# Dense mixture of experts replaced by routed tiles in an attention and expert block

## The diff under test

The experts become sparse. Sequences form six groups (6, 6, 6, 6, 4, 4). For each sequence, a count over the tokens ahead (two small matmuls, `RK`) gives every token and choice a slot in its expert's part of `xs` in DRAM; GpSimd scatters the normalised rows, high and low halves, with 8 indirect DMAs (`SC`). At a group's end VectorE makes a table of tiles (`TAB`), each 256 rows of one expert: 31 tiles for 6 sequences, 23 for 4, 170 in all. From two steps later on tiles run in the first half of the steps, up to 6 a step, 8 from step 25 on, without limit in the tail: load rows (256 KB) and weights (512 KB), transpose (`EX`), first layer and gelu (`EU`), second layer (`ED`), store. After a group's last tile, each of its sequences is gathered back (8 indirect DMAs, `CL`), weighted and summed (`CB`) and normalised (`LNF1`, `LNF2`); the shared layer's output and the residual wait in DRAM meanwhile. Expert weights are split into halves in steps 1 to 3 and kept in DRAM.

The score passes interleave: 12 of the 32 score tiles for the maxima move between the transposed scores, in the first six units of the second half. The maxima are turned in two halves (`MC0`, `MT0`, `MC1`, `MT1`). Some work changes engine: the rope sum and the low half go from VectorE to GpSimd and the high half to ScalarE (`RC`), the copy of the shared layer's high half to ScalarE (`SH`), and the normalised rows are split before they are turned, so XT needs no subtraction. The program is unrolled as before.

```diff
-FIRST_HALF = (
-    "OT3", "D2", "D3", "AT0", "AT1", "D4", "WO0", "WO1", "D5", "LNO1", "D6", "D7", "LNO2", "D8", "LNC1", "D9",
...
-SCORES_AT = "1110011100100100000101011010011012121111211120000000000"
+GROUPS = (6, 6, 6, 6, 4, 4)
+TS = 256
+NTL = [(2 * L * n) // TS + NE - 1 for n in GROUPS]
+SLOTS_EARLY, SLOTS_LATE, LATE_FROM = 6, 8, 25
+FIRST = (
+    "OT3 A A E E AT0 AT1 E A A E WO0 WO1 E A A LNO1 E E A A LNO2 E E A A LNC1 E E A A E LNC2 E A A E XT0 E "
+    "XT1 E A A MC0 E RT S0 S1 MT0 A A S2 S3 SH0 S4 S5 SH1 A A S6 S7 SH2 V0 V1 SH3").split()
+A_IN_UNIT = {n: 2 for n in range(6)}
+BETWEEN = {0: ["GX", "DS0"], 1: ["DS1", "GATE"], 2: ["LNA1"], 3: ["CU", "RK", "LNA2"], 4: ["XA0", "XA1"],
+           5: ["POS", "OT0", "Q0"], 6: ["MC1", "Q1", "MT1"], 7: ["RC0", "SC", "Q2"], 8: ["RC1", "REP0", "TAB", "CL"],
+           9: ["OT1", "Q3", "RC2"], 10: ["RC3", "PF"], 11: ["CB"], 12: ["LNF1"], 13: ["OT2", "LNF2"]}
...
+            def load_rows(t):
...
+                row = sp.value_load(tab[0:1, g % 2, 0, t - T0[g]:t - T0[g] + 1], min_val=0, max_val=ROWS - TS)
+                sp.dma_start(xt[:, t % 2, :, :], xs[bass.ds(row, TS), :].rearrange("(p u) d -> p u d", u=2)
+                             ).then_inc(x_in[t % 2], 16)
+            def load_weights(t):
...
+                e = sp.value_load(tab[0:1, g % 2, 1, t - T0[g]:t - T0[g] + 1], min_val=0, max_val=NE)
+                sp.dma_start(wbuf[:, t % 3, :], wexp[bass.ds(e, 1)].rearrange("o p c -> p (o c)")
+                             ).then_inc(w_in[t % 3], 16)
...
+                elif item[:2] == "EU":
+                    pe.wait_ge(w_in[t % 3], 16 * (t // 3 + 1))
+                    wait_emptied(pe, s, f"EX{t}")
...
+                    for m in range(2):
+                        last = three(dst[:, m * TS:(m + 1) * TS],
+                                     [(w[:, kt * HR + m * P:kt * HR + (m + 1) * P],
+                                       w[:, ECOLS + kt * HR + m * P:ECOLS + kt * HR + (m + 1) * P],
+                                       xT[:, t % 2, 0, kt, :], xT[:, t % 2, 1, kt, :]) for kt in range(KT)])
...
+                    A(gel[:, t % 2, :], bank(s, item), ACT.Gelu, scale=1.0 / WS)
+                    A(eh_h[:, t % 2, :], bank(s, item), ACT.Gelu, scale=1.0 / WS).then_inc(done(s, item), 1)
...
+                elif item == "SC":
+                    pool.wait_ge(pos_step, s.count("c", 3, 3))
+                    pool.wait_ge(xr_lo, s.count("c", 1, 1))
+                    for k in range(2):
+                        for t in range(NT):
+                            nc.gpsimd.indirect_dma_start(
+                                out=xs, out_offset=bass.IndirectOffsetOnAxis(
+                                    ap=slots[:, c % 2, k * NT + t:k * NT + t + 1], axis=0),
+                                in_=xr[:, t, :], in_offset=None).then_inc(scat, 16)
+                elif item[:2] == "CL":
...
+                    for k in range(2 * NT):
+                        nc.gpsimd.indirect_dma_start(
+                            out=yg[:, n % 2, k, :], out_offset=None, in_=ys[GROUP_OF[n]],
+                            in_offset=bass.IndirectOffsetOnAxis(ap=places[:, n, k:k + 1], axis=0)
+                        ).then_inc(gath[n % 2], 16)
...
+                elif item[:2] == "CB":
+                    for k in range(2):
+                        for t in range(NT):
+                            last = V.scalar_tensor_tensor(shd[:, n % 2, t, :], yg[:, n % 2, k * NT + t, :],
+                                                          gates_of[:, n, k * NT + t:k * NT + t + 1],
+                                                          shd[:, n % 2, t, :], ALU.mult, ALU.add)
```

More of the change, by code:

```diff
@@ L19 @@
 MS = HS // P
-MR = HR // P
 EPS = 1e-5
@@ L31 @@
 SD0 = SB0 + KT * HS
-EU0 = SD0 + MS * D
-ED0 = EU0 + NE * KT * HR
-RW0 = ED0 + NE * MR * D
+RW0 = SD0 + MS * D
 WCOLS = RW0 + KT * NE
-NCH = 7
+NCH = 3
 CH = WCOLS // NCH
-assert CH * NCH == WCOLS and CH <= 4 * L
-NS = H * 2
+assert CH * NCH == WCOLS and CH <= 4 * L and WO0 <= CH
+EW0 = WCOLS
+ECOLS = 2 * KT * HR
+NA = H * 2
 NQ = 16
@@ new lines @@
+LO = [sum(GROUPS[:g]) for g in range(len(GROUPS))]
+HI = [lo + n - 1 for lo, n in zip(LO, GROUPS)]
+NTL = [(2 * L * n) // TS + NE - 1 for n in GROUPS]
+T0 = [sum(NTL[:g]) for g in range(len(GROUPS))]
+NTILES = sum(NTL)
+CAP = [L * n + TS for n in GROUPS]
+BASE = [sum(NE * CAP[h] for h in range(g)) for g in range(len(GROUPS))]
+SPARE = BASE[-1] + NE * CAP[-1]
+ROWS = SPARE + (NE - 1) * TS
+NTMAX = max(NTL)
+JMAX = 2 * max(GROUPS)
+GROUP_OF = [g for g, n in enumerate(GROUPS) for _ in range(n)]
+TILE_GROUP = [g for g, n in enumerate(NTL) for _ in range(n)]
@@ new lines, with number, tile_stream @@
+UNBANKED = ("SC", "SH")
+def stage_of(item):
+    if item.startswith(STAGE_A):
+        return "a"
+    return "b" if item.startswith(STAGE_B) else "c"
+def number(item):
+    return int("".join(ch for ch in item if ch.isdigit()))
+def tile_stream():
+    tiles, sums, done = {}, {}, -1
+    nxt, turned, upped, at, summed = 0, [], [], 0, 0
+    last_down = {}
+    while summed < NB:
+        tiles[at], sums[at] = [], []
+        tail = at > NB
+        for g, hi in enumerate(HI):
+            for n in range(LO[g], hi + 1):
+                if n == summed and last_down.get(g, at) < at and (tail or len(sums[at]) < 2) \
+                        and (at >= LATE_FROM or len(sums[at]) < 1):
+                    sums[at].append(n)
+                    summed += 1
+        for _ in range(10 ** 6 if tail else SLOTS_LATE if at >= LATE_FROM else SLOTS_EARLY):
+            if upped:
+                t = upped.pop()
+                tiles[at].append(f"ED{t}")
+                if t == T0[TILE_GROUP[t]] + NTL[TILE_GROUP[t]] - 1:
+                    last_down[TILE_GROUP[t]] = at
+            if turned:
+                upped.append(turned.pop())
+                tiles[at].append(f"EU{upped[-1]}")
+            if nxt < NTILES and at >= HI[TILE_GROUP[nxt]] + 2:
+                turned.append(nxt)
+                tiles[at].append(f"EX{nxt}")
+                nxt += 1
+            elif not upped and not turned:
+                break
+        at += 1
+    return tiles, sums, at
@@ L109, with __init__ @@
 class Step:
-    def __init__(self, i, at, base, per):
-        self.i, self.at, self.base, self.per = i, at, base, per
+    def __init__(self, at, tiles, sums):
+        self.at = at
         self.has = {s: 0 <= at + SHIFT[s] < NB for s in SHIFT}
[L116 to L123, removed]
+        self.plan = {}
+        self.sums = sums
+        self.program = list(self.order(tiles))
@@ new lines, in order @@
+    def order(self, tiles):
+        if self.at in (1, 2, 3):
+            tiles = [f"EW{e}" for e in range(4 * self.at - 4, min(4 * self.at, NE + 1))] + tiles
+        places = FIRST.count("E")
+        k, a = 0, 0
+        for word in FIRST:
+            if word == "E":
+                yield from (("item", t) for t in tiles[k * len(tiles) // places:(k + 1) * len(tiles) // places])
+                k += 1
+            elif word == "A":
+                if self.has["b"]:
+                    yield "A", a
+                    a += 1
+            elif self.has[stage_of(word)]:
+                yield "item", word
+        for n in range(NQ):
+            if self.has["b"]:
+                for p in range(2):
+                    if p < A_IN_UNIT.get(n, 0):
+                        yield "A", a
+                        a += 1
+                    yield "C", 2 * n + p
+                if n >= 4 and n % 4 == 0:
+                    yield "G", n // 4 - 1
+                if n >= 1:
+                    yield "W", n - 1
+            for word in BETWEEN.get(n, []):
+                if word in ("CL", "CB", "LNF1", "LNF2"):
+                    if self.at <= NB:
+                        yield from (("item", f"{word}_{m}") for m in self.sums)
+                elif word == "PF":
+                    yield "item", word
+                elif word == "TAB":
+                    if self.at - 1 in HI:
+                        yield "item", word
+                elif self.has[stage_of(word)]:
+                    yield "item", word
+        if self.has["b"]:
+            yield "W", NQ - 1
+            yield "G", 3
+        if self.has["a"]:
+            yield "item", "REP1"
+        if self.at > NB:
+            for k, m in enumerate(self.sums):
+                yield from (("item", f"CL_{c}") for c in self.sums[(k + 1 if k else 0):k + 2])
+                for word in ("CB", "LNF1", "LNF2"):
+                    yield "item", f"{word}_{m}"
@@ L125, in count, with seq @@
     def count(self, stage, per, c):
-        return self.i * per + (SHIFT[stage] * per + c)
+        return (self.at + SHIFT[stage]) * per + c
+    def seq(self, stage):
+        return self.at + SHIFT[stage]
     def first(self, stage):
         return self.at + SHIFT[stage] == 0
[L133 to L141, removed]
@@ L172, in block_program, with banked @@
```

(186 more changed lines are left out.)

937 lines of the change are left out of this document (559 added, 378 removed), and 3 rows, old and new, of the table FIRST_HALF.

## The computation

```python
x = x + layernorm(attention(layernorm(x)))           # q, k, v, rope, softmax, Wo
xf = layernorm(x).reshape(-1, 256)
shared = (silu(xf @ sw1) * (xf @ sw3)) @ sw2          # 256 -> 512 -> 256
s = sigmoid(xf @ router_w.T)
_, top = top_k(s + router_bias, 2)
gates = s[top] / (s[top].sum() + 1e-9)
comb = one_hot(top) weighted by gates                 # 8 numbers for each token, 6 of them 0
h = gelu(einsum('nd,edh->neh', xf, ew1))              # 256 -> 256, every expert
routed = einsum('ned,ne->nd', einsum('neh,ehd->ned', h, ew2), comb)
x = x + layernorm(shared + routed)
```

## The kernel as it stood

| | |
|---|---|
| time, median of 3 | 3847.5 us (3846.36 to 3847.81) |
| time of the profiled execution | 3846.28 us |
| its span | 3844.2 us |
| TensorE (PE) busy | 3654.8 us, 95% of the span |
| VectorE (DVE) busy | 2893.4 us, 75% |
| ScalarE (ACT) busy | 2318.2 us, 60% |
| GpSimd (POOL) busy | 1338.8 us, 35% |
| the chain that ended last | PE 69%, DVE 10%, ACT 9%, POOL 5% |
| DMA | 130.39 MB, mean 34 GB/s |

### One profiled run, no edit

How to read it: one execution, slowest core, us unless ns; L and a number is a source line. 1 busy time by engine, 2 the same in 40 slices (tenths; PEclk the granted TensorE clock), 3 DMA queues, 4 the chain that set the end, 5 groups by cost and what they waited for, 6 DMA issues and landing times.

```text
span 3844.2 us, 65016 instructions
## 1 busy us (share of the span) xinstructions
PE 3654.8 (95%) x24704; PEld 1744.3 (45%) x24704; DVE 2893.4 (75%) x5995; ACT 2318.2 (60%) x3528; POOL 1338.8 (35%) x1288
## 2 busy tenths in 40 slices
PE   3899999999999999999999999999999999999997
PEld 0244454444444444444444444444544444444445
DVE  7677778777778777788777787777787777787753
ACT  1566656656656656666666556666566566566664
POOL 1222444323443323443223443224443234433235
PEclk6899999999999999999999999999999999999999
DMA  3011000111010111010110010110001110101100
GB/s 109 27 34 40 26 31 27 36 40 40 21 36 23 40 40 33 24 40 23 40 40 28 29 40 23 40 40 26 32 27 35 40 40 22 36 23 40 34 18 17
DMA packets 83959, 130.39 MB, mean 34 GB/s; under 512 B 15808, under 2 KB 66112, under 8 KB 83648
## 3 DMA queue, kind: packets, MB, share of 16 engines
q1 hardware_dynamic: 82640, 119.41, 9.7%
q10 hardware_dynamic: 1008, 6.82, 0.5%
HBM read 41.24 MB, written 16.78 MB: 15 GB/s over the span
## 4 chain that ended last, share of the span: by engine, by line
PE 69%; DVE 10%; ACT 9%; POOL 5%; issue 3%; SPq 2%; DMA 2%; POOLq 0%; DVEq 0%; ACTq 0%
PE psum L371 43%; PE psum L446 10%; PE psum L417 6%; PE psum L433 6%; ACT probs L617 6%; DVE negm L977 4%; PE psum L403 4%; POOL x L697 2%; ACT tok L553 2%; POOL rstd L690 2%; SPq L325 2%; DVE st L741 2%; DMA qS<-mrows 2%; DVE tok L869 1%; DVE cT_l L851 1%
## 5 line engine op out<-in xcount | busy, mean ns | idle before, releaser
L977 DVE TENSOR_REDUCE negm<-psum 128x2 f32<-128x1024 f32 x1024 | 1224.1, 1219 | 135.3 <-PE psum L417 133.6
L617 ACT ACTIVATE probs<-psum 128x1024 f32<-128x1024 f32 x1024 | 984.7, 1025 | 206.5 <-PE psum L433 206.0
L708 POOL TENSOR_TENSOR y<-y,oT 128x512 f32<-128x512 f32 x224 | 284.0, 1268 | 1872.6 <-ACT oT L585 1868.2
L712 POOL TENSOR_TENSOR eh_l<-rope,eh_h 128x512 f16<-128x512 f32 x512 | 587.3, 1155 | 201.0 <-ACT eh_h L597 191.6
L371 PE MATMUL psum<-cT_h,w_hi 128*128 128x512 f16 x1536 | 588.3, 383 | 2.3 <-ACT eh_h L597 2.3
L371 PE MATMUL psum<-cT_l,w_hi 128*128 128x512 f16 x1536 | 582.7, 379 | 0.0
L371 PE MATMUL psum<-cT_h,w_lo 128*128 128x512 f16 x1536 | 582.7, 379 | 0.0
L371 PE MATMUL psum<-w_hi,eh_h 128*128 128x256 f16 x2048 | 561.2, 274 | 7.6 <-DVE y L890 7.6
L371 PE MATMUL psum<-w_hi,eh_l 128*128 128x256 f16 x2048 | 558.2, 273 | 0.0
L371 PE MATMUL psum<-w_lo,eh_h 128*128 128x256 f16 x2048 | 558.2, 273 | 0.0
L446 PE MATMUL psum<-probs,vaug 128*32 128x512 f32 x4096 | 545.5, 605 | 10.9 <-DVE vaug L859 9.9
(11 more groups left out here) (119 smaller groups left out, 5225.9 us busy)
## 6 DMA issues: line engine op xcount, KB each, us to landing
xin<-x_dram SPq DMA_DIRECT2D x32, 512.0 KB, 3.4
qS<-rot_h SPq DMA_DIRECT2D x256, 64.0 KB, 2.4
kS<-rot_h SPq DMA_DIRECT2D x256, 64.0 KB, 2.5
x<-x_dram SPq DMA_DIRECT2D x32, 512.0 KB, 3.2
x1old<-x SPq DMA_DIRECT2D x32, 512.0 KB, 3.6
out_dram<-y SPq DMA_DIRECT2D x32, 512.0 KB, 2.8
qS<-rot_l SPq DMA_DIRECT2D x128, 64.0 KB, 2.4
kS<-rot_l SPq DMA_DIRECT2D x128, 64.0 KB, 2.4
```

The costliest lines, as they stand in the source:

```text
L617: A(probs[:, n % 2, 2 * p:2 * p + 2, :].rearrange("p a b -> p (a b)"), pair(m), ACT.Exp, scale=SM).then_inc(exp_done, 1)
L708: TT(half, half, oT[:, k % 2, :], ALU.add).then_inc(y_added, 1)
L712: TT(eh_l[:, n, :], hid[:, n % 2, :], eh_h[:, n, :], ALU.subtract).then_inc(h_lo, 1)
L977: V.tensor_reduce(negm[:, qt, :, j], pair(n).rearrange("p (a b) -> p a b", b=L), axis=AX.X, op=ALU.max, negate=True).then_inc(scores_max, 1)
```

## On the chip

Run time went up by 27.3%.

The changed kernel takes 4893.1 us (median of 4, 4891.2 to 4906.6) against 3847.4 us: a ratio of 1.273 (95% interval 1.270 to 1.275). The forecast was 3250 us.

A forecast was written before the change was run, and what follows sets the result against it. TensorE was to bound the steps, plus waits: start 45, seven steps without tiles 595, eighteen with six tiles 1746, seven with eight 714 and tail 150 sum to 3250 us, range 3080 to 3430.

The forecast's parts named there:

- TensorE sets the time, so what leaves it counts: Steady state: TensorE, busy 112 of 115 us per sequence, bounds the time until another engine or chain of waits takes over.
- 6 to 8 us for waits: Per step, added because both score passes hand PSUM pairs between three engines at 75 to 85% load.
- 42 us of routed matmuls per step: TensorE: the dense experts' 192 matmuls of 256 columns and 96 of 512 leave, about 21 + 21 us.
- put 17 us back: TensorE: 5.3 tiles per sequence, each with matmuls of 2.7 us and transposes of 0.5 us, add 17 us.
- the other engines' mean loads: Per sequence, VectorE at 77 us and ScalarE near 68 us; no other engine was to pass TensorE's 90 us.
- the rival: Indirect DMAs and loads, in order on GpSimd and SyncE, hold steps at 115 us, plus tail: 3950 us; slower 0.06.
- the DMAs' price: GpSimd: 16 indirect DMAs of unshown cost come, while 16 subtractions of 1.16 us leave.
- The tail: End of the kernel: 23 tiles and the last sums, with little to hide them, 150 us.

## Review

### Why the prediction was wrong

A step is the time of one sequence in the pipeline. Its second half runs from the first to the last of the 32 exponentials of the attention; its first half is the rest, in the kernel before with all the score maxima, which VectorE takes.

**The step that failed: "TensorE sets the time, so what leaves it counts", with 6 to 8 us for waits.** The prediction took 42 us of routed matmuls per step out of a TensorE that was busy for 112 of 115 us, put 17 us back, held the 90 us against the other engines' mean loads (77 and 68 us), and added 6 to 8 us for waits: steps of 85 to 102 us. The loads came nearly so (VectorE 71 us, ScalarE 54 us and with six tiles 70 us per step, TensorE 101 us with six tiles at its lower clock). The conclusion and the term for waits failed: TensorE stood idle for 34 of the 123 us of a step without tiles and for 31 of 132 us with six. Steps took 120 to 133 us without tiles, 130 to 132 us with six, 141 to 147 us with six and a gathered sequence, and 146 to 168 us in the last seven, against 116 us before. Two slips of the working change little: twelve matmuls in 1.42 us are 0.118 us each and not 0.11, so 45 us leave and 18 us come; and the rival's own terms, 45 + 32 x 115 + 150, give 3875 us and not 3950.

**Main cause: the step is two phases in a row, each with another engine close behind TensorE, and the new order made the second phase longer by more than the first became shorter.** In the kernel before, VectorE worked 62.6 of the 72 us of the first half (32 maxima tiles among the items): 87%, hidden in its mean of 89 of 115 us. So at most some 10 us stood between TensorE and the next bound. With two thirds of the routed products taken away in the unchanged order, 28 us of TensorE work per step by the prediction's prices, the step went from 116 to 110 us and the kernel from 3847 to 3632.8 us; VectorE was then busy for 60.9 of the 66.2 us of the first half, and its maxima made 42.9% of the chain that ended last there, against 4.7% before. In the second half, where only two of the 32 routed items stood, there was next to nothing to gain (44.3 to 43.5 us). A mean over both phases had promised 25 us.

**The new order ate this and more, before any routed work.** Without scatter, tiles and gather the changed kernel took 3956.4 us: first halves 703 us shorter than before, second halves 836 us longer.
- *Interleaving*, 157 us net without the routed part and 162 us with it, each by the run that put the maxima back. Uses of the two PSUM pairs alternate, so with maxima and exponentials in turn each pass has one pair. In the first half, four maxima run back to back; in the units of the second half, each waits for TensorE to refill its pair, which waits for VectorE. VectorE's timeline of the kernel after (start, duration, idle time before):

```profile
666.38 4.61 DVE L1401 TENSOR_REDUCE negm<-psum 128x2 f32<-128x1024 f32 x4
...
721.68 1.23 DVE L1401 TENSOR_REDUCE negm<-psum 128x2 f32<-128x1024 f32 x1 [0.49 <-PE psum L676]
723.61 1.23 DVE L1401 TENSOR_REDUCE negm<-psum 128x2 f32<-128x1024 f32 x1 [0.71 <-PE psum L676]
```

  That is 1.15 us apiece against 1.93 us from start to start, and VectorE's gates and norms stand between the tiles, in front of the exponentials as well. No run separates the single pair from these items.
- *The rope on three engines*, 112 us in the kernel without routed part and interleaving: with it back on VectorE, second halves lost 139 us and first halves gained 35 us. VectorE was relieved in a half where it was not the bound (busy for 36.6 of 73.6 us).
- The rest of the 836 us, some 213 us, is not isolated: with interleaving and rope undone, second halves are still 47 us without and 52 us or more with a finished sequence in the step, against 44 us. That sequence's final norm lies there in the queues. This kernel, without any routed work, takes 3686.8 us, and so still more than the 3250 us forecast with it.

**The routed work was not hidden: 937 us more** (4893 - 3956), 353 us in first halves, 302 us in second halves, 282 us in the tail.
- *Scatters and gathers* hold GpSimd for 1.25 to 1.27 us each from start to start, 16 for a sequence, and nothing behind them in its queue moves. GpSimd's timeline of the kernel after in a step without tiles (the last two of eight scatters, then the rope), and ScalarE's:

```profile
750.97 0.96 POOL L1066 DMA_INDIRECT xs<-xr,slots  x1 [0.30 <-issue]
752.24 0.96 POOL L1066 DMA_INDIRECT xs<-xr,slots  x1 [0.30 <-issue]
753.22 1.27 POOL L1043 TENSOR_TENSOR rope<-rope 128x512 f32<-128x512 f32 x1
```

```profile
754.52 0.63 ACT L911 ACTIVATE rot_h<-rope 128x512 f16<-128x512 f32 x1 [4.59 <-POOL rope L1043]
755.06 1.92 ACT L944 ACTIVATE probs<-psum 128x1024 f32<-128x1024 f32 x2
```

  ScalarE stands 4.59 us in front of a rope copy, and its exponentials behind that. Putting the DMAs behind the rope gained nothing in all (4887.5 us): steps without a gather became some 5 us shorter, those with one some 5 us longer, since ScalarE then waited for the gathered sequence's norm (530 us over the run, 214 us before) with TensorE's next input behind it. The prediction called the DMAs' price unshown and gave them no term but a rival of 3950 us, in which they and the loads hold each step at 115 us. The DMAs do hold the steps, but they are not the main cause: every step between the first and the last took longer than that, and without any indirect DMA they still took 114 to 126 us. The loads hold little: TensorE waited 49 us for a tile's rows and 4 us for its weights in the whole run.
- *Six tiles* lengthen a first half by 9 us (49.0 to 58.2 us), under the 19 us that the prediction has for their TensorE work (17 us for 5.3 tiles): the tiles themselves cost less than forecast.
- *The tail* was put at 150 us and took 384 us behind the last exponential. The last sequence's own work, its scatter and the gathers of two earlier sequences take 107 us (the kernel before has a tail of 107 us too). Then 23 tiles take 135 us: they come one every 5.2 to 6.9 us, as each waits for its gelu and its low half (the chain that ended last is there on TensorE for 78 us, on GpSimd for 27 and on ScalarE for 23), and the slower ones run at a granted clock of 0.73, the others at 0.95. Then eight sequences are gathered with 64 indirect DMAs, with nothing but GpSimd's part of the final norms and sums between them: from 4749 us to the end 142 us. VectorE's next sum, after a wait through all the tiles, and the first and last starts of those DMAs in GpSimd's timeline:

```profile
4762.30 3.38 DVE L1377 SCALAR_TENSOR_TENSOR shd<-yg,gates_of,shd 128x256 f32<-128x256 f32 x8 [157.94 <-DMA yg<-ys,places]
```

```profile
4749.08 1.01 POOL L1077 DMA_INDIRECT yg<-ys,places  x1 [0.16 <-issue]
...
4867.08 0.95 POOL L1077 DMA_INDIRECT yg<-ys,places  x1 [0.30 <-issue]
```

**Not the main cause: the clock.** It fell from a mean of 0.987 to 0.808, and in a second half to 0.74, which looks like a culprit. With TensorE filled by useless matmuls the clock there rose to 0.95; the half went from 74 to 70 us and the kernel from 4893 to 4974 us. That run adds work too, so the chain that ended last is the better witness: in this half of 73.6 us it is on TensorE for 27 us, on VectorE for 21 us and on GpSimd for 11 us; in the kernel before, on TensorE for 36 of 44.3 us and on VectorE and GpSimd not at all. What was added is VectorE and GpSimd. The full clock would shorten the 27 us by some 7 us (an estimate, 27 x 0.26), of 29 us of growth.

The Trainium skill's page Perfetto Trace Analysis, section Optimization Strategy, says that kernels can have several regimes with different most-contended engines, and that interleaving the regimes may then help. The first part is what the halves show once TensorE is relieved in the old order (VectorE busy for 60.9 of 66.2 us in one, TensorE for 41.8 of 43.5 us in the other); before that TensorE led in both. The second did not hold in this kernel, where undoing the interleaving gained 162 us; here both passes share two PSUM pairs.

### What to carry to other kernels

Read the loads by phase, not by step: the second busiest engine of a phase, not its mean, says how far the phase can shrink when the first is relieved, and cutting that work in the old order shows it at the price of one run. When two passes share two buffers that alternate, ask what interleaving them leaves to each: here it was one buffer. Count an indirect DMA as time of the queue that issues it, and look at everything behind it there, and at what stands behind its result in other queues: moving the scatters and gathers made the steps without a gather shorter and those with one longer. What has no later work to hide behind, the tail, is paid in full.

### What the runs showed of the hardware

An indirect DMA of 128 rows of 1 KB occupies GpSimd for 0.94 to 0.97 us in most cases, with 0.30 us to the next. Eight value matmuls of one unit took 1.06 us at a granted clock of 1.00 (2.4 GHz) and 1.93 us at 0.50 (1.2 GHz), one line of TensorE's timeline of the kernel after each:

```profile
739.45 1.06 PE L702 MATMUL psum<-probs,vaug 128*32 128x512 f32 x8
...
757.58 1.93 PE L702 MATMUL psum<-probs,vaug 128*32 128x512 f32 x8
```

52 useless matmuls added to a second half raised its granted clock from 0.74 to 0.95 and left it 4 us shorter, so work added to a waiting TensorE can cost nothing where it stands. In the first halves, where 24 were added, the same kernel became 131 us longer over the run.
